# First two stages without GpSimd's products, and the second mixture's shares spread by DMA

**Trace summary.** The page is one execution under the profiler, slowest core; times in us unless marked ns, Lnnn a source line. Parts: engine busy times, 40 slices in busy tenths (PEclk is TensorE's granted clock), DMA queues, the critical chain, the costliest instruction groups (busy, mean ns, idle before and its releaser), DMA issues.

```text
span 1392.2 us, 18985 instructions
## 1 busy us (share of the span) xinstructions
PE 935.8 (67%) x6380; PEld 585.9 (42%) x6416; DVE 945.9 (68%) x1842; ACT 493.8 (35%) x923; POOL 656.7 (47%) x655
## 2 busy tenths in 40 slices
PE   1300265888610999998366657667995899895798
PEld 1100133666400566665133334423443576674455
DVE  6999887899840455554877887555565678985432
ACT  1320332100110344444166757522221455563421
POOL 3850451778535233335577767730002444454643
PEclk9655577999865999999655555579998788996799
DMA  9230030111013156636311140200001101100000
GB/s 359 91 121 0 1 91 0 31 46 30 1 38 124 43 152 153 152 111 213 113 45 32 36 91 24 77 1 1 0 0 36 24 15 27 27 13 1 0 31 32
DMA packets 80462, 82.89 MB, mean 60 GB/s; under 512 B 32240, under 2 KB 66928, under 8 KB 79856
## 3 DMA queue, kind: packets, MB, share of 16 engines
q1 hardware_dynamic: 71248, 66.00, 16.3%
q0 software_dynamic: 3504, 10.56, 2.7%
q10 hardware_dynamic: 5616, 5.11, 1.1%
HBM read 50.96 MB, written 24.84 MB: 54 GB/s over the span
## 4 chain that ended last, share of the span: by engine, by line
PE 44%; DVE 33%; POOL 10%; issue 6%; DMA 3%; ACT 3%; SPq 1%; DVEq 0%; ACTq 0%; POOLq 0%
PE bank L1130 7%; DVE work L1384 4%; PE bank L2387 4%; PE bank L1152 4%; PE bank L2206 3%; PE bank L1758 3%; PE bank L2226 2%; POOL work L708 2%; POOL expert_rows L1051 2%; PE bank L1767 2%; DVE work L450 2%; PE bank L250 2%; DVE work L587 2%; DVE xn L240 2%; DVE work L589 2%
## 5 line engine op out<-in xcount | busy, mean ns | idle before, releaser
L1130 PE MATMUL bank<-work,stg 128*128 x449 | 106.3, 388 | 57.1 <-issue 56.1
L1056 POOL TENSOR_TENSOR wq<-stg,wq 128x512 bf16<-128x512 f32 x39 | 59.7, 1530 | 123.3 <-ACT wq L1108 123.3
L1004 DVE SCALAR_TENSOR_TENSOR stg<-xn,bank 128x512 f32<-128x512 f32 x39 | 26.8, 688 | 123.8 <-ACT xn L1103 123.8
L1384 DVE TENSOR_REDUCE work<-bank 128x2 f32<-128x512 f32 x128 | 82.0, 681 | 32.6 <-PE bank L1519 32.6
L1495 ACT ACTIVATE work<-bank 128x512 f32<-128x512 f32 x128 | 69.4, 593 | 70.4 <-PE bank L1540 70.0
L1320 POOL TENSOR_TENSOR xn<-work,xn 128x512 bf16<-128x512 f32 x64 | 78.7, 1253 | 29.9 <-ACT xn L1504 29.9
L237 POOL TENSOR_TENSOR rstd<-veps,nhalf 128x4 f32<-128x4 f32 x32 | 33.0, 1078 | 126.3 <-DVE veps L228 114.3
L1130 PEld LDWEIGHTS bank<-work,stg 128*128 128x128 bf16 x468 | 45.6, 99 | 103.6 <-issue 59.8
L708 POOL TENSOR_TENSOR work<-ctxT 128x256 f32<-128x256 f32 x128 | 74.9, 613 | 26.1 <-PE bank L799 25.9
L1970 POOL TENSOR_TENSOR work<-work,a_c 128x512 f32<-128x512 f32 x64 | 66.2, 1052 | 41.7 <-DVE a_c L2029 41.7
L250 PE MATMUL bank<-ident,xn 128*128 128x128 f32 x160 | 33.4, 390 | 68.7 <-DVE xn L240 65.6
(11 more groups left out here) (327 smaller groups left out, 2565.0 us busy)
## 6 DMA issues: line engine op xcount, KB each, us to landing
stg<-in_experts SPq DMA_DIRECT2D x24, 512.0 KB, 3.6
xT<-in_keys SPq DMA_DIRECT2D x16, 512.0 KB, 4.5
expert_rows<-work SPq DMA_DIRECT2D x1, 4992.0 KB, 32.0
expert_outs<-xn ACTq DMA_DIRECT2D x39, 128.0 KB, 1.8
key_halves<-xT SPq DMA_DIRECT2D x16, 256.0 KB, 4.6
work<-key_halves SPq DMA_DIRECT2D x16, 256.0 KB, 6.2
query_halves<-work SPq DMA_DIRECT2D x48, 64.0 KB
work<-query_halves SPq DMA_DIRECT2D x32, 96.0 KB, 2.3
```

Source lines behind the costliest of these rows:

```text
L1130: last = nc.tensor.matmul(bank[1 + 2 * (j % 2) + u][:, :], m4_xg[j % 3][:, (a * CK + c) * P:(a * CK + c + 1) * P], w[:, o:o + I1], start=c ...
L1384: nc.vector.tensor_reduce(a2_nmax[b % 2][:, 2 * h:2 * h + 2], bank[n % 2][:, :].rearrange("p (q l) -> p q l", q=2), AX.X, ALU.max, negate= ...
```

**Old kernel.**

| what | value |
|---|---|
| time, median of 3 runs | 1393.14 us (1392.5 to 1396.89) |
| the profiled execution's own time | 1393.9 us |
| its span | 1392.2 us |
| busy: PE, DVE, ACT, POOL | 67%, 68%, 35%, 47% |
| mean granted TensorE clock | 0.786 of full speed |
| chain that ended last: PE, DVE, POOL | 44%, 33%, 10% |

**Reference program.**

```python
x = x + tanh(g_xattn[0]) * wkv(decay, first, k=layernorm(x), v=c)      # stage 1: a decaying scan over time
x = x + tanh(g_ffn[0]) * ffn4bit(layernorm(x), W1, b1, W2, b2)         # stage 2
x = x + tanh(g_xattn[1]) * conv(c, c, layernorm(x), ssm_kernel, D)     # stage 3
x = x + tanh(g_ffn[1]) * mixture1(layernorm(x))                        # stage 4: float32 experts
x = x + tanh(g_xattn[2]) * attention2(layernorm(x), c, c)              # stage 5
x = x + tanh(g_ffn[2]) * mixture2(layernorm(x))                        # stage 6
...                                                                    # stages 7 and 8
# wkv, for each time step (k is the normalised x, v the context):
y_t = (e1 * aa + exp(ww - q) * vt) / (e1 * bb + exp(ww - q))           # ww = first + kt
# ffn4bit: input, weights, hidden values and biases are rounded to steps:
h = einsum('bsd,fd->bsf', x_q, W1_q) + b1_q
h_q = fake_quant(relu(h), s2, 0, 15)
out = einsum('bsf,df->bsd', h_q, W2_q) + b2_q
# mixture2, 8 experts of 176 in bfloat16, two per token, and a shared expert in float32:
he = sigmoid(ge) * ue
de = einsum('nei,ehi->neh', he, wd)
out = x + shared_out + (comb[:, :, None] * de).sum(axis=1)
```

**Patch.**

- The remainders of chunks 0 to 8 are made on TensorE (the identity times the chunk, minus the identity times its bfloat16 part) and copied out by ScalarE; those of chunks 9 to 14 move from stage 2 to stage 3, so that GpSimd makes 30 halves there instead of 18, one after every second head instead of every third.
- In stage 1 GpSimd makes one product with the context instead of two; the second is the first scaled by ScalarE.
- In stage 2 the second bias is rounded as two columns of 128, set on a diagonal, and added by a float32 product of ones with that diagonal in the down product's accumulation; GpSimd's sums go. The wait that held the second pair of groups back until the first was through becomes a wait per group.
- In mixture 2 the shares go to DRAM once and come back spread over the rows by DMA, into 16 buffers; the spread product goes, a block takes two banks and three blocks are in turn, and the shared expert's two blocks come first in a group. The load of the last stage's weights comes later, as the buffers lie where it goes.

```diff
@@ -356,6 +359,7 @@
             act.wait_ge(wkv_u, 1)
+            at_.add(nc.scalar.activation(wkv_eun, wkv_un, ACT.Exp))
@@ -365,6 +369,12 @@
                                              bias=wkv_un[:, c:c + 1]).then_inc(xT_ready, 1)
+            act.wait_ge(act_step, at_.now())
+            for k in range(CK * NG):
+                o = k % CK * B * S + k // CK * GT
+                act.wait_ge(ev_ready, k + 1)
+                nc.scalar.activation(evc[:, o:o + GT], ev[:, o:o + GT], ACT.Copy,
+                                     scale=wkv_eun[:, k % CK:k % CK + 1]).then_inc(evc_ready, 1)
@@ -374,12 +384,8 @@
                         pool.wait_ge(xT_ready, XT_AT[1] + i * 4 + p * 2 + c + 2)
-                        nc.gpsimd.tensor_tensor(ev[:, ds(o, GT)], ek[:, ds(o, GT)], ctxT[:, ds(o, GT)], ALU.mult)
-                        nc.gpsimd.tensor_tensor(evc[:, ds(o, GT)], ekc[:, ds(o, GT)], ctxT[:, ds(o, GT)],
+                        nc.gpsimd.tensor_tensor(ev[:, ds(o, GT)], ek[:, ds(o, GT)], ctxT[:, ds(o, GT)],
                                                 ALU.mult).then_inc(ev_ready, 1)
-            for k in range(9):
-                m1_low(pool, k, 0)
-                m1_low(pool, k, 1)
@@ -398,7 +404,10 @@
                                                    yT[c][:, b * S:(b + 1) * S], ident[:, :])
-                last.then_inc(y_back, 1)
+                    if c == CK - 1:
+                        last.then_inc(y_back, 1)
+                    m1_residual(pe, g * CK + c)
+            m1_residual(pe, 8)
@@ -443,6 +452,7 @@
                 nc.vector.tensor_copy(seg(num[c], 0, 1), seg(ctxT[:, ds(o, GT)], 0, 1))
+                dve.wait_ge(evc_ready, g * 2 + c + 1)
@@ -548,8 +558,13 @@
             act.wait_ge(f0_wq, 2)
+            act.wait_ge(consts_ready, 1)
+            nc.scalar.activation(negb[:, :], identb[:, :], ACT.Copy, scale=-1.0)
+            m1_high(act, 0)
             for k in range(9):
-                m1_high(act, k)
+                if k + 1 < 9:
+                    m1_high(act, k + 1)
+                m1_low_out(act, k)
@@ -562,10 +577,15 @@
             rounded_bias(dve, b1q, col("b1"), sc[:, 0:1], isc[:, 0:1], t8)
+            rounded_bias(dve, b2q, col("b2"), 1.0, isc[:, 1:2], [t[:, 0:CK] for t in t8])
+            for c in range(CK):
+                last = nc.vector.tensor_scalar(b2d[:, c * P:(c + 1) * P], ident[:, :], b2q[:, c:c + 1], None, ALU.mult)
+            last.then_inc(f0_b2, 1)
...
                 for p in range(2):
-                    dve.wait_ge(xT_ready, XT_AT[2] + i * 2 + 1)
+                    if i:
+                        dve.wait_ge(f0_xb, i * 2 + p)
@@ -576,8 +596,6 @@
             dve.wait_ge(f0_xb, NG + 1)
-            rounded_bias(dve, b2g, row("b2"), sc[:, 1:2], isc[:, 1:2], t256)
-            nc.vector.tensor_scalar(b2g, b2g, gates[:, 4:5], None, ALU.mult).then_inc(f0_b2, 1)
@@ -590,7 +608,6 @@
                     dve.wait_ge(f0_mm2, i * 2 + p + 2)
-                    dve.wait_ge(f0_bias, i * 2 + p + 2)
@@ -602,17 +619,6 @@
             ln_root(pool, 1)
-            pool.wait_ge(f0_b2, 2)
-            for g in range(0, NG):
-                pool.wait_ge(f0_xr, g + 1)
-                xg = xb(g * GB, GB).rearrange("p (b c) -> p b c", c=C)
-                nc.gpsimd.tensor_tensor(xg, xg, b2g.unsqueeze(1).to_broadcast([P, GB, C]),
-                                        ALU.add).then_inc(f0_bias, 1)
-            pool.wait_ge(x_done[1], X_DONES[1])
-            for k in range(9, 15):
-                m1_pool_high(pool, k)
-                m1_low(pool, k, 0)
-                m1_low(pool, k, 1)
@@ -621,7 +627,7 @@
                     act.wait_ge(f0_xr, i * 2 + p + 1)
-                    act.wait_ge(tr_ready, TR_AT[2] + i * 2 + 1)
+                    act.wait_ge(tr_ready, TR_AT[2] + (i * 2 + p if i else 1))
@@ -641,7 +647,7 @@
                     pe.wait_ge(f0_xb, i * 2 + p + 2)
-                    pe.wait_ge(xT_ready, XT_AT[2] + i * 2 + 1)
+                    pe.wait_ge(xT_ready, XT_AT[2] + (i * 2 + p if i else 1))
@@ -661,13 +667,17 @@
                 for p in range(2):
+                    g = i * 2 + p
...
                     pe.wait_ge(x_done[2], i * 4 + 1)
+                    if g == 0:
+                        pe.wait_ge(f0_b2, 2)
                     for b in range(GB):
+                        out = bank[4 + 2 * p + b // 2][:, (b % 2) * C:(b % 2 + 1) * C]
+                        nc.tensor.matmul(out, ones[:, :], b2d, start=True, stop=False)
                         for m in range(M0):
-                            last = nc.tensor.matmul(bank[4 + 2 * p + b // 2][:, (b % 2) * C:(b % 2 + 1) * C],
-                                                    h_q[p][m][:, b * S:(b + 1) * S], w2q[:, m * C:(m + 1) * C],
-                                                    start=m == 0, stop=m == M0 - 1)
+                            last = nc.tensor.matmul(out, h_q[p][m][:, b * S:(b + 1) * S], w2q[:, m * C:(m + 1) * C],
+                                                    start=False, stop=m == M0 - 1)
@@ -697,7 +707,7 @@
             pool.wait_ge(x_done[2], X_DONES[2])
-            prep = 30
+            prep = 18
@@ -710,7 +720,7 @@
                     last.then_inc(conv_kv_ready, 1)
-                    if h % 3 == 2 and prep < 48:
+                    if h % 2 == 1 and prep < 48:
@@ -777,7 +787,7 @@
             norm_scalar(act, 3)
-            for k in range(15, 24):
+            for k in range(9, 24):
@@ -885,20 +895,35 @@
-        def m1_pool_high(pool, k):
-            pool.wait_ge(m1_stg[k % 2], 16 * (k // 2 + 1))
+        def m1_residual(pe, k):
+            pe.wait_ge(m1_whi, k + 1)
+            if k:
+                pe.wait_ge(m1_wlo, k)
             _, _, at = m1_chunk(k)
-            pt.add(nc.gpsimd.tensor_copy(m1_w[:, at:at + CH], stg[:, (k % 2) * CH:(k % 2 + 1) * CH]))
+            w = CH // 2
+            for half in range(2):
+                o = half * w
+                nc.tensor.matmul(bank[6 + half][:, :], ident[:, :], stg[:, (k % 2) * CH + o:(k % 2) * CH + o + w],
+                                 start=True, stop=False)
+                nc.tensor.matmul(bank[6 + half][:, :], negb[:, :], m1_w[:, at + o:at + o + w], start=False,
+                                 stop=True).then_inc(m1_res, 1)
+
+        def m1_low_out(act, k):
+            if k == 6:
+                act.wait_ge(load["rt"], RT_LOADED[4])
+            _, _, at = m1_chunk(k)
+            w = CH // 2
+            for half in range(2):
+                o = half * w
+                act.wait_ge(m1_res, 2 * k + half + 1)
+                last = nc.scalar.activation(m1_w[:, at + EW + o:at + EW + o + w], bank[6 + half][:, :], ACT.Copy)
+            last.then_inc(m1_wlo, 1)
...
             if half == 0:
-                if 9 <= k < 15:
-                    pool.wait_ge(pool_step, pt.now())
-                else:
-                    pool.wait_ge(m1_whi, k + 1 if k < 9 else k - 6 + 1)
-                if k == 6:
-                    pool.wait_ge(load["rt"], RT_LOADED[4])
+                pool.wait_ge(m1_whi, k + 1)
+                pool.wait_ge(m1_wlo, k)
@@ -1615,6 +1640,41 @@
         MS = MI2 + 2
+        NSH = 16
+        M_ORDER = (MI2, MI2 + 1) + tuple(range(MI2))
+        m2_share = [wa[:, n * 256:(n + 1) * 256].bitcast(BF16) for n in range(NSH)]
+        m2_comb, COMB_AT = a2_kin[0], A2_KIN[0]
+        m2_shared, SHARE_AT = a2_kload + a2_kout, 16 * B // 2
+
+        def share_parts(m):
+            first = m * P // I2
+            cut = min((first + 1) * I2 - m * P, P)
+            return [(first, 0, cut)] + ([(first + 1, cut, P)] if cut < P else [])
+
+        def share_at(g, m):
+            return g * MI2 + m
+
+        SHARE_UP_TO = {}
+        for n in range(NG * MI2):
+            before = SHARE_UP_TO.get((n % 4, n // 4 - 1), SHARE_AT)
+            SHARE_UP_TO[n % 4, n // 4] = before + 16 * len(share_parts(n % MI2))
+
+        def m2_share_sync(sp):
+            sp.wait_ge(m2_gated, 3)
+            sp.dma_start(dram["comb"], comb2T).then_inc(m2_comb, 16)
+            sp.wait_ge(m2_comb, COMB_AT + 16)
+            for n in range(NG * MI2):
+                g, m = n // MI2, n % MI2
+                if n >= 4:
+                    sp.wait_ge(m2_shared[n % 4], SHARE_UP_TO[n % 4, n // 4 - 1])
+                if n >= NSH:
+                    gb, mb = (n - NSH) // MI2, (n - NSH) % MI2
+                    sp.wait_ge(m2_act, gb * MS + 2 + mb + 2)
+                for e, lo, hi in share_parts(m):
+                    sp.dma_start(m2_share[n % NSH][lo:hi, :],
+                                 dram["comb"][e:e + 1, g * GT:(g + 1) * GT].to_broadcast([hi - lo, GT])).then_inc(
+                                     m2_shared[n % 4], 16)
+
@@ -1697,23 +1757,25 @@
                         dve.wait_ge(m2_down, g)
-                    for m in range(MS):
-                        gate, up, share = (bank[3 * (m % 2) + n] for n in range(3))
```

(81 more changed lines are left out.)

**Effect.** Change in run time: -3.9%.

The kernel after takes 1340.06 us (median of 4 runs, 1339.31 to 1340.17); the kernel before took 1395.02 us beside it (1392.5 to 1397.28). The ratio is 0.9605, with a 95% interval of 0.9584 to 0.9627. 1343 was forecast.

What follows compares the result with a forecast made beforehand. VectorE, slowed by GpSimd, was taken to pace stage 1, with ScalarE and TensorE limiting stage 2's blocks after the change. Terms 14 + 18 - 4 + 20 = 48 us; predicted 1343 us, range 1322 to 1363.

Steps and rivals of the forecast that it cites:

- forecast 14 us: Stage 1: 17 us to be had on five slowed outputs, counted as 14 because GpSimd keeps one product in two at the start.
- five outputs that GpSimd had slowed at 8.00 us each: Stage 1: the first five of eight outputs take 61.5 us; undisturbed, with two additions and one wait, about 44.
- 2.17 us for a scan: Stage 1: a scan lasts 2.17 us while GpSimd is busy, 1.22 once it has no more weight remainders to make.
- TensorE's remainders, feared as a brake on the transposes: Slower side: remainders wait for weight transfers and hold back transposes; with GpSimd setting stage 3 and late shares, about 1405 us; slower 0.04.
- forecast 18 us net: Stage 2: some 20 us from hidden blocks and 5 from rounding, less about 7 for bias products.
- The hidden blocks: Stage 2: the first sixteen take 37 us beside GpSimd; near 1 us a block, that gives back some 20 us.
- The pipelined rounding of the input and the smaller bias rounding: Stage 2: the pipelined quantisation and the smaller bias rounding together give 5 us.
- The bias products: Stage 2: sixteen float32 bias products on TensorE, 0.4 to 0.8 us each, cost about 7 us.
- charged 4 us: Stage 3: twelve halves of remainders moved in, 1.16 us each on GpSimd, mostly hidden behind busy VectorE; cost 4 us.
- forecast 20 us: Second mixture: gain of 20 us from dropped share products and most of TensorE's waiting for VectorE.
- 20 of 36 us: Second mixture: 18.0 us of share products, partly overlapped, and most of 17.9 us of TensorE's waits; 20 counted.
- The shared expert first: Second mixture: with three pairs of banks it removes most TensorE waits; its 7 us of products hide the transfers of shares.

**Why the prediction was right, and which steps were off.**

**The main cause.** The kernel went from 1395.0 to 1340.1 us. By the traces 34 of 54 us come from stages 1 and 2, where GpSimd worked beside VectorE and made its instructions longer, and now hardly does. Before, GpSimd was busy 47.5 of the first 61 us of stage 1's outputs and a scan took up to 2.2 us; after, it is idle from the second output on and a scan takes 1.22. With stage 1's weight remainders put back on GpSimd alone, scans took 1.3 to 2.1 us for just as long as GpSimd worked, stage 1 took 9.0 us more and the kernel 1354.3 us. With the splitting of six chunks put back on GpSimd in stage 2, which nothing there waits for, the stage took 13.4 us more and the kernel 1353.6 us. Both runs show that the cost was VectorE's longer instructions, not a wait for GpSimd's results. The other 12 of the 34 us no run put back: what GpSimd's second product in stage 1 and its bias sums in stage 2 cost is read from the traces before and after alone. Of the rest 19 us come from the second mixture.

**Which instructions were slowed.** Not all. All eight reciprocals of stage 1 took the same time in the kernel before, beside GpSimd and without it (shortest/median/longest ns):

```profile
L450 DVE RECIPROCAL work<-work x8: 3352/3353/3353, 49.9 to 123.7; 128x512 f32<-128x512 f32 x8
```

Scans (1.22 us without GpSimd, 2.2 beside it), sums of two operands (0.75 and 1.57) and the scaling by a scalar (0.48 and 2.45) take 1.8 to 5 times as long beside it. In the convolution, stage 3, VectorE's sums (one operand) and products (one operand in PSUM) took 1.07 and 0.41 us before and after, although GpSimd became 12.6 us busier there; before the change none of the 64 sums took less than 1.05 or more than 1.09 us, the last ones, made after GpSimd was through, included. The Trainium skill, page "SBUF — State Buffer", section "Who interferes with whom", says that VectorE and GpSimd share one pair of ports, which an instruction locks for its whole length, and that a VectorE instruction with at most one input in SBUF, outside the modes that use two ports, does not contend. The traces agree where they can tell: the reciprocal, with one input, stays at 3.35 us, and the scan, with two, goes from 1.22 to 2.2. The scaling by a scalar has one input and goes from 0.48 to 2.45 us; by that rule it would have run in a mode that uses two ports, which no run here shows by itself.

**Stage 1**, forecast 14 us, came to 13.0. The sum, five outputs that GpSimd had slowed at 8.00 us each, less something for its one product left at the start, held: the first output still takes 13.0 us and the next four 8.00 each, with two additions and one wait between. The forecast's 2.17 us for a scan in that stretch was the reading of its start; over the five outputs the first scans took 2.17, 2.18, 2.06, 1.84 and 1.23 us. TensorE's remainders, feared as a brake on the transposes, fitted between them: VectorE waits 2.1 us for transposes from the second output on, where it waited 2.6 before.

**Stage 2**, forecast 18 us net, came to 21.2, but two terms were off and cancelled in part. The hidden blocks gave 21.3 us (37.1 to 15.8) for the 20 forecast. The pipelined rounding of the input and the smaller bias rounding were to give 5 and gave 0.8: the first hidden block starts 28.8 us into the stage instead of 29.6. The four groups of input are now turned by ScalarE and TensorE one right after the other, 3.15 us each, and VectorE, done with its rounding, waits 6.4 us in one piece for that; before, it waited 5.4 us in three pieces, with 4 us of bias rounding among them. The bias products were to cost 7, and by TensorE's timeline they do take 0.44 us each, 7.0 for the sixteen, but the stretch after the first sixteen hidden blocks grew by only 0.9: four of them are made before it, and the granted TensorE clock there is 0.94 of full speed instead of 0.78, so that the other products run faster (a mean of 273 ns instead of 315 for a down product). That the denser TensorE is what raised the clock was not tried. That the terms come out near the forecast together is in part luck.

**Stage 3** was charged 4 us for the work moved into it and took 0.1: GpSimd had the room (its products waited 26.1 us for TensorE before and 7.7 after), and VectorE, which is busy 129 of the 141 us, isn't slowed by it.

**The second mixture**, forecast 20 us, came to 18.8, but the reason given was partly wrong. The forecast counted 20 of 36 us, the 18 that TensorE spent on the products which spread the shares and the 18 that it waited for VectorE. Putting such a product back alone made the stage 6.8 us longer, having TensorE wait for the block two before instead of three before made it 12.5 us longer, and with both the mixture took 178.7 us, about the 177.8 of before. The shared expert first, which the forecast counted among the gains because it hides the first transfer, is a loss: with the shared expert last and all else as after, the kernel took 1329.2 us. The transfer then shows once, for 4.0 us, but at the end of the mixture TensorE waits 1.9 us instead of 5.6 and keeps its full clock.

**The sum.** The forecast time was not quite its own sum: 48 us off the 1393.1 of before is 1345, and 1343 was named. By the traces the change gave 53.8 us; the 6 more are mostly stage 2 (3 more) and the 4 us charged to stage 3 that did not come, and stage 1 and the mixture gave 1 us less each.

**What to carry to other kernels.**

Before moving work to an idle GpSimd, look at what VectorE does meanwhile: beside instructions that read two operands from SBUF (scans went from 1.22 to 2.2 us) or scale one by a scalar (0.48 to 2.45) it wasn't free here, beside sums of one operand or products from PSUM it was. So the remainders of the same six chunks, which cost 13 us in stage 2 (with their bfloat16 parts made on GpSimd too), cost 0.1 in stage 3. In a loop that TensorE, ScalarE and VectorE close over PSUM banks, a third set of banks was worth nearly twice the product that was removed (12.5 and 6.8 us). Put work that depends on no other engine last, where it covers the working off of what came before; hiding a transfer of 4 us at the start was worth less than a full pipeline at the changes of group and at the end (8.1 us net).

**What was not expected of the hardware.**

A 128 x 4 copy on VectorE took 1.23 us beside GpSimd and 0.16 without: here a short instruction paid as much for the neighbour (1.07 us) as a scan of 512 elements a row did (0.96). And 5.6 us of waiting at the end of the mixture was followed by products at half the pace (2.53 us for eleven instead of 1.37, at a granted clock of 0.50), where a wait of 1.9 us was not (1.00).
